# Loads in one queue by due date, mask and zeroing work on GpSimd, and a new hand-written order in a two-layer attention kernel on 8 cores

## The chip, the cores and the metric

The kernel runs on all 8 cores of one Trainium2 chip (two dies of four cores). Each core has TensorE (PE, matmuls), VectorE (DVE), ScalarE (ACT), GpSimd (POOL), SyncE (SP, which here only issues DMAs) and 16 DMA engines. The batch of 64 sequences is split into 8 per core, and the cores don't talk to each other. The metric is the device time of the slowest core in microseconds (us).

## The reference

Two blocks of the same kind run one after the other on `x` of 64 sequences x 64 tokens x 256 channels, both conditioned on `cond` (64 x 512), with 16 heads of 16 channels.

```python
# layer 0: linear attention, key mask
xn = layernorm(x) * scale + bias
q, k, v = xn @ Wq + bq, xn @ Wk + bk, xn @ Wv + bv
k = where(mask0, -inf, k); v = where(mask0, 0, v)
q = softmax(q over a head's channels); k = softmax(k over the tokens)
y = q @ (k^T v)                       # per sequence and head
scale, shift = split(silu(cond) @ film_W + film_b)
x = x + silu(layernorm(y) * (1 + scale) + shift) @ Wo + bo
# layer 1: ordinary attention, additive mask (1 - mask1) * -1e6, values times mask1
xn = layernorm(x) * w + b
att = softmax(q k^T + (1 - mask1) * -1e6)
y = att @ (v * mask1)
x = x + silu(layernorm(y) * (1 + scale) + shift) @ Wo + bo
```

## The kernel before, in words

A core's 8 sequences make 4 tiles (TILES) of 128 tokens, two sequences each. Every step of the two layers is done per tile, t = 0 to 3, and the tiles overlap. All engines are programmed by hand with semaphores. Each engine has a table in `START` (lines 51 to 153) that gives each of its steps, per tile, a place in one common order of 321 places; the engine's program is its own steps sorted by these places, so the table fixes each engine's order, and semaphores alone fix the times. `BANK` (156 to 182) says which of PSUM's 8 banks a step of a tile writes, and `take` (364) makes PE wait until the bank's last reader is done. `FILL` and `WARM_UP` (37, 183) are counts of dummy matmuls on `ones_bf`, whose results nobody reads.

Names that the prediction uses, with their lines. An index behind a name is the tile (k0_0 is k0 of tile 0).

- Loads: SP (337 to 346) loads `first` (x of tile 0, all bias and scale columns, mask1 by columns), `x_rest` (tiles 1 to 3), `by_seq` (cond and mask1 by rows), waits for `wq`, and then loads `film_w0`, `w1` (all weights of layer 1) and `film_w1`. ACT (905 to 909) loads `wk0`, `mask0`, `wq0`, `wv0`, `wo0` in its own queue.
- z_stats, z_rstd, z_norm (683 to 689, 847 to 849): the first layernorm, on DVE, POOL and DVE. x_t0 (433): PE turns the normed tile, ACT applies scale and bias in two halves of 128 channels (`gained`, 914).
- k0 (434 to 444): mask row by a rank-one product, then four products of 128x128; q0 and v0: two products of 128x256 each. k0_max, k0_shift on DVE and k0_e on ACT are the softmax over tokens; q0 (bias on DVE), q0_max, q0 on POOL (871) and q0_e on ACT that over channels. k0_rec and k0_norm finish k.
- qk_t, att0, y0, y_t0, out0: transposes, k^T v, q times that, the turned y, the output product. cond_silu and cond make `cond_t` for `film0` and `film1`.
- mask1 (655 to 666): `split_mask1` on DVE writes the additive mask of layer 1 as three bf16 pieces, five small instructions each waiting for the one before; SP then copies them into 12 rows (348 to 352) that `scores` adds by a small product.
- v1: the values of layer 1 sit in a tile of 128 x 2176 that must be zero but for its blocks; DVE zeroes it at line 670 and sets columns of ones at 674.
- heads (850 to 863) on POOL: small masks of heads, seven short instructions in a chain; masks (864) finishes them.

```python
            sp.dma_start(by_seq_sb[:, :], by_seq).then_inc(by_seq_in, 16)
            sp.wait_ge(wq0_in, 16)
            sp.dma_start(film_w[0][:, :, :], film_w0).then_inc(film_w_in[0], 16)
```

Of the kernel before, what the change touches and what calls it, by code (L numbers as in the profile page):

```python
# [36 lines left out]
WARM_UP = 60  # L37
# [81 lines left out]
    "act": dict(
        v1=(181, 207, 228, 257),  # L120
        x_t0=(7, 19, 25, 50),
        cond=(46,),
        k0_e=(29, 37, 61, 94),
        q0_e=(35, 48, 90, 118),
        qk_t=(59, 69, 104, 133),
        film_row0=(88,),
        film0=(108, 122, 145, 185),
        tanh0=(115, 135, 155, 189),
        x_t1=(151, 173, 204, 233),
        q1=(168, 192, 221, 250),  # L130
        film_row1=(140,),
        probs0=(200, 213, 245, 270),
        probs1=(196, 242, 252, 273),
        probs_t0=(224, 237, 262, 279),
        probs_t1=(217, 264, 266, 282),
        silu_set=(285,),
        film1=(294, 301, 308, 314),
    ),
# [17 lines left out]
BANK = {
    "x_t0": (2, 3, 0, 6),
    "k0": (1, 3, 7, 2),
    "q0": (2, 2, 2, 7),
    "v0": (5, 4, 0, 7),  # L160
    "cond_t": (6,),
    "qk_t": (3, 5, 6, 2),
    "att0": (0, 6, 3, 3),
    "y0": (4, 5, 2, 2),
    "film0": (1,),
    "film_t0": (4,),
    "y_t0": (1, 1, 0, 4),
    "out0": (6, 7, 0, 6),
    "x_t1": (1, 5, 7, 1),
    "k1": (6, 5, 7, 1),  # L170
    "q1": (1, 0, 4, 4),
    "film1": (1,),
    "scores0": (2, 3, 4, 2),
    "film_t1": (7,),
    "scores1": (6, 0, 2, 4),
    "v1": (1, 2, 0, 7),
    "probs_t0": (6, 7, 0, 5),
    "probs_t1": (5, 6, 1, 1),
    "y1": (0, 7, 6, 2),
    "y_t1": (3, 7, 5, 6),  # L180
    "out1": (2, 0, 1, 2),
}
# [17 lines left out]
def build(nc, first, x_rest, by_seq, mask0, wk0, wq0, wv0, wo0, w1, film_w0, film_w1, out):  # L200
    with ExitStack() as ctx:
# [884 lines left out]
```

## Time and profile before

| what | us |
|---|---|
| median of 3 runs (lowest, highest) | 71.65 (71.47 to 71.84) |
| the profiled execution | 71.69 |
| its span on the slowest core (core 5) | 70.0 |
| spans of the other cores | 68.8 to 69.5 |
| PE, DVE, ACT, POOL busy on core 5 | 63.3, 54.7, 46.5, 35.4 |

The span is from the first to the last instruction of one core; 1.7 us of the profiled execution lie outside it. Matmuls are pipelined and their ends are modelled, so a busy PE in the table isn't PE at its peak; idle time in brackets in the timeline is what an engine did not hide. The chain of waits is the path that ended last, followed back from the end.

### The profile page before, as it was taken

What the parts mean: (1) busy time and instruction counts of PE and PEld (TensorE: products, weight loads), DVE (VectorE), ACT (ScalarE), POOL (GpSimd) and SP (SyncE); (2) the same over time, 40 slices, a digit from 0 to 9 for tenths busy, and PEclk for the clock granted to TensorE, in tenths of its full rate; (3) what the DMA queues carried; (4) which work ended last, traced back from release to release, by engine and by line L of the source; (5) the groups of instructions that cost most, each with busy time, mean ns of one, the idle gap of its engine ahead of it and who ended that gap; (6) DMA issues with size and microseconds to landing.
All of it is one profiled execution on the core that took longest, in us unless ns stands there. A gap on an engine that the chain in (4) does not pass through costs nothing.

```text
span 70.0 us, 2242 instructions; the slowest of 8 cores (68.8 to 70.0 us)
## 1 busy us (share of the span) xinstructions
PE 63.3 (90%) x837; PEld 51.9 (74%) x837; DVE 54.7 (78%) x161; ACT 46.5 (66%) x143; POOL 35.4 (51%) x75
## 2 busy tenths in 40 slices
PE   3999799999959999899999999999999999999900
PEld 3999678888744895746897987997898898867600
DVE  2924949779999999796999999997959796964330
ACT  0170408997730969868626996998968998999400
POOL 5005797357954443456464344999990443470000
PEclk9999999999999999999999999999999999999999
DMA  0799899999950000000000000000000000000314
GB/s 0 178 247 241 290 314 331 361 328 318 328 173 6 11 6 2 1 0 0 9 0 0 0 0 9 0 0 0 9 0 0 9 0 0 0 0 1 108 62 143
DMA packets 2093, 6.10 MB, mean 87 GB/s; under 512 B 409, under 2 KB 1049, under 8 KB 1698
## 3 DMA queue, kind: packets, MB, share of 16 engines
q1 hardware_dynamic: 1504, 4.25, 20.0%
q10 hardware_dynamic: 578, 1.71, 7.9%
q8 instruction: 7, 0.11, 0.7%
q14 instruction: 4, 0.03, 0.2%
HBM read 5.41 MB, written 0.52 MB: 85 GB/s over the span
## 4 chain that ended last, share of the span: by engine, by line
PE 66%; DVE 13%; DMA 6%; POOL 4%; issue 3%; ACT 2%; DVEq 0%; POOLq 0%
PE psum L393 13%; PE psum L385 12%; PE psum L379 7%; DMA first_sb<-in_first 6%; PE psum L537 6%; PE psum L570 6%; PE psum L601 5%; PE psum L586 5%; PE psum L404 3%; PE psum L558 3%; PE psum L493 2%; ACT h L926 2%; POOL z_rstd L849 2%; PE psum L412 2%; PE psum L551 1%
## 5 line engine op out<-in xcount | busy, mean ns | idle before, releaser
L917 ACT ACTIVATE x_t<-psum,first_sb 128x128 f32<-128x128 f32 x16 | 6.5, 453 | 5.7 <-PE psum L379 5.6
L393 PE MATMUL psum<-x_t,w_sb 128*128 128x128 f32 x64 | 8.0, 278 | 0.0
L393 PEld LDWEIGHTS psum<-x_t,w_sb 128*128 128x128 f32 x64 | 7.5, 192 | 0.3
L418 PE MATMUL psum<-ones_bf 128*128 128x128 bf16 x60 | 5.9, 293 | 1.1 <-DVE ones_bf L668 1.1
L418 PEld LDWEIGHTS psum<-ones_bf 128*128 128x128 bf16 x60 | 5.7, 139 | 1.1 <-DVE ones_bf L668 1.1
L892 POOL TENSOR_TENSOR v<-v,bias_v 128x512 f32<-128x512 f32 x4 | 4.8, 1196 | 2.7 <-ACT v L976 2.7
L792 DVE TENSOR_REDUCE scores_max<-psum 128x8 f32<-128x512 f32 x8 | 5.3, 682 | 0.7 <-PE psum L558 0.7
L926 ACT ACTIVATE h<-psum,film 128x64 f32<-128x64 f32 x16 | 5.2, 404 | 0.7 <-PE psum L379 0.7
L797 DVE TENSOR_TENSOR scores<-psum,scores_max 128x512 f32<-128x512 f32 x8 | 5.4, 683 | 0.1
L976 ACT ACTIVATE v<-psum,first_sb 64x128 f32<-64x128 f32 x16 | 5.0, 360 | 0.6 <-PE psum L537 0.5
L990 ACT ACTIVATE probs<-scores 128x512 f32<-128x512 f32 x8 | 4.7, 630 | 0.7 <-DVE scores L797 0.6
L947 ACT ACTIVATE k_e<-psum,k_shift 128x64 f32<-128x64 f32 x16 | 4.9, 330 | 0.0
L1010 ACT ACTIVATE h_silu<-psum,film 128x64 f32<-128x64 f32 x16 | 4.8, 388 | 0.0
L997 ACT COPY probs_t<-psum 128x512 f32<-128x512 f32 x8 | 4.4, 591 | 0.3 <-PE psum L570 0.3
L570 PE MATMUL psum<-ident,probs 128*128 128x128 f32 x32 | 4.5, 277 | 0.1
L983 ACT ACTIVATE q<-psum,first_sb 128x128 f32<-128x128 f32 x8 | 2.5, 365 | 2.8 <-PE psum L393 2.8
L537 PE MATMUL psum<-w_sb,x_t 128*64 128x128 f32 x64 | 4.4, 279 | 0.0
L601 PE MATMUL psum<-w_sb,h_silu 128*128 128x256 f32 x16 | 4.3, 391 | 0.1
L874 POOL TENSOR_TENSOR q<-q,q_max 128x256 f32<-128x256 f32 x4 | 2.5, 620 | 3.7 <-DVE q_max L721 3.7
L586 PEld LDWEIGHTS psum<-v,probs_t 128*64 128x64 f32 x128 | 4.0, 138 | 0.5 <-issue 0.3
L586 PE MATMUL psum<-v,probs_t 128*64 128x34 f32 x128 | 4.3, 225 | 0.0
L385 PE MATMUL psum<-wo_sb,h_silu 128*128 128x256 f32 x16 | 4.3, 391 | 0.0
(129 smaller groups left out, 167.2 us busy)
## 6 DMA issues: line engine op xcount, KB each, us to landing
film_w_sb<-in_film_w SPq DMA_DIRECT2D x2, 1024.0 KB, 9.2
w_sb<-in_w SPq DMA_DIRECT2D x1, 1024.0 KB, 9.3
wo_sb<-in_wo ACTq DMA_DIRECT2D x1, 640.0 KB, 9.1
x_rest_sb<-in_x_rest SPq DMA_DIRECT2D x1, 384.0 KB, 5.6
wq_sb<-in_wq ACTq DMA_DIRECT2D x1, 384.0 KB, 6.6
wv_sb<-in_wv ACTq DMA_DIRECT2D x1, 384.0 KB, 7.9
out<-x_rest_sb SPq DMA_DIRECT2D x3, 128.0 KB, 2.4
wk_sb<-in_wk ACTq DMA_DIRECT2D x1, 256.0 KB, 4.5
```

The costliest lines, as they stand in the source:

```text
L385: mm = pe.matmul(dst, x_t[:, k, :], weights[:, k, :], start=(k == 0), stop=(k == HALVES - 1))
L393: mm = pe.matmul(dst[:, c], weights[:, k, c], x_t[:, k, :], start=(fresh and k == 0), stop=(k == HALVES - 1), skip_group_check=not fresh)
L418: pe.matmul(bank("x_t0", 0)[:, 0:P], ones_bf[:, :], ones_bf[:, :], start=True, stop=True)
L537: mm = pe.matmul(bank("v1", t)[T * odd:T * odd + T, s * P:(s + 1) * P], x_t[:, t, k, T * s:T * s + T], wqv1[:, k, c:c + P], start=(k == 0) ...
L570: mm = pe.transpose(bank(f"probs_t{u}", t)[:, c:c + P], probs[:, t % 2, r, half, :, :].rearrange("p o n -> p (o n)"), ident[:, :])
L586: mm = pe.matmul(y1_pairs(t)[c, q, :, :], probs_t[:, t % 2, r, half, c], v1[:, t, s, q, :, :], start=True, stop=True)
L601: mm = pe.matmul(bank("out1", t)[:, 0:D], h_silu[:, t, k, :], wo[1][:, k, :], start=(k == 0), stop=(k == HALVES - 1))
L792: dve.tensor_reduce(scores_max[:, t, 2 * u:2 * u + 2, :], unit_scores(t, u), AX.X, ALU.max).then_inc(scores_max_done[u], 1)
L797: dve.tensor_tensor(scores[:, t % 2, 2 * u:2 * u + 2, :, :, :].rearrange("p b h o n -> p b (h o) n"), unit_scores(t, u), scores_max[:, t, ...
L917: ins = act.activation(x_t[:, t, half, :], ps[:, half * P:(half + 1) * P], ACT.Identity, bias=column(f"norm_bias{layer}", half), scale=col ...
L926: ins = act.activation(h[:, t, half, T * s:T * s + T], part(half, s), ACT.Identity, bias=film[layer][:, 1, half, n:n + 1], scale=film[laye ...
L976: ins = act.activation(v1[n, t, q, :, o, 0:DH], bank("v1", t)[n, q * P:(q + 1) * P].rearrange("p (m c) -> p m c", c=DH), ACT.Copy, scale=m ...
```

## The change

What it does: all eight big loads are issued by SP in one queue, in the order first, wk0, x_rest, wq0, wv0, wo0, film_w0, w1, film_w1, without the wait for wq; ACT issues only mask0 and by_seq. The mask split moves from DVE to POOL. The zeroing of v1 moves from DVE's start to POOL (place 106), the ones from DVE's start to DVE's place 157. The heads chain goes to POOL's first place. ACT signals each half of x_t0 and x_t1, and PE's products wait by half; k0 runs its first-half products for both output halves first. cond is done between x_t0_0 and k0_0. All places of START and all of BANK are new; WARM_UP goes from 60 to 42 dummies and FILL from 14 to 10 before k0_0 and from 8 and 3 to 6 and 2 before y_t1.

```diff
-WARM_UP = 60
+WARM_UP = 42
...
 START = {
     "pe": dict(
-        x_t0=(5, 14, 20, 42),
-        k0=(10, 23, 31, 66),
-        q0=(15, 28, 41, 86),
-        v0=(43, 53, 98, 106),
-        cond=(64,),
-        qk_t=(52, 65, 97, 127),
-        att0=(63, 78, 110, 138),
-        y0=(74, 85, 119, 148),
+        x_t0=(7, 19, 22, 39),
+        k0=(12, 28, 33, 52),
+        q0=(18, 40, 41, 59),
+        v0=(26, 76, 94, 108),
+        cond=(10,),
+        qk_t=(51, 84, 89, 116),
+        att0=(68, 98, 104, 135),
+        y0=(75, 107, 114, 144),
...
     "dve": dict(
-        z_stats=(0, 6, 8, 11),
-        mask0=(4,),
-        z_norm=(2, 12, 16, 36),
-        cond_silu=(56,),
-        mask1=(60,),
+        v1_ones=(157,),
+        b_norm=(97, 124, 137, 170),
+        z_stats=(1, 8, 11, 15),
+        mask0=(2,),
+        z_norm=(5, 17, 20, 37),
+        cond_silu=(6,),
+        cond=(14,),
...
     "act": dict(
-        x_t0=(7, 19, 25, 50),
-        cond=(46,),
-        k0_e=(29, 37, 61, 94),
-        q0_e=(35, 48, 90, 118),
+        x_t0=(9, 25, 30, 46),
+        cond=(4,),
+        k0_e=(34, 50, 57, 86),
+        q0_e=(48, 66, 82, 112),
...
     "pool": dict(
-        heads=(3,),
-        z_rstd=(1, 9, 13, 21),
-        masks=(17,),
-        q0=(30, 45, 80, 113),
+        v1_zero=(106,),
+        mask1=(31,),
+        heads=(0,),
+        z_rstd=(3, 13, 16, 24),
+        masks=(21,),
+        k0_norm=(47, 62, 80, 102),
+        q0=(42, 56, 71, 87),
+        b_rstd=(92, 119, 132, 160),
...
 FILL = {
-    "k0": (14, 0, 0, 0),
-    "y_t1": (0, 8, 3, 0),
+    "k0": (10, 0, 0, 0),
+    "y_t1": (0, 6, 2, 0),
 }
...
             sp.dma_start(first_sb[:, :], first).then_inc(first_in, 16)
+            sp.dma_start(wk0_sb[:, :], wk0).then_inc(wk0_in, 16)
             sp.dma_start(x_rest_sb[:, :, :], x_rest).then_inc(x_rest_in, 16)
-            sp.dma_start(by_seq_sb[:, :], by_seq).then_inc(by_seq_in, 16)
-            sp.wait_ge(wq0_in, 16)
+            sp.dma_start(wq0_sb[:, :], wq0).then_inc(wq0_in, 16)
+            sp.dma_start(wv0_sb[:, :], wv0).then_inc(wv0_in, 16)
+            sp.dma_start(wo0_sb[:, :], wo0).then_inc(wo0_in, 16)
             sp.dma_start(film_w[0][:, :, :], film_w0).then_inc(film_w_in[0], 16)
...
+            def onto_mask(dst, x_t, weights, ready, before):
+                for k in range(HALVES):
+                    pe.wait_ge(ready, before + k + 1)
+                    for half in range(HALVES):
+                        c = slice(half * P, (half + 1) * P)
+                        mm = pe.matmul(dst[:, c], weights[:, k, c], x_t[:, k, :], start=False, stop=(k == HALVES - 1), skip_group_check=True)
+                return mm
...
+                for _ in turn(step, start["v1_ones"]):
+                    dve.wait_ge(v1_zero, 1)
+                    for o in range(2):
+                        n = slice(T * o, T * o + T)
+                        ins = dve.memset(v1[n, :, :, :, o, DH:VB].rearrange("p t s q c -> p (t s q) c"), 1.0)
+                    ins.then_inc(v1_blocks_ready, 1)
...
+                for _ in turn(step, start["mask1"]):
+                    split_mask1()
+                for _ in turn(step, start["v1_zero"]):
+                    pool.memset(v1[:, :, :, :, :, :].rearrange("p t s q o c -> p (t s q o c)"), 0.0).then_inc(v1_zero, 1)
...
-            act.dma_start(wk0_sb[:, :], wk0).then_inc(wk0_in, 16)
             act.dma_start(mask0_i[:, :], mask0.rearrange("s n -> (s n)").unsqueeze(0)).then_inc(mask0_in, 16)
-            act.dma_start(wq0_sb[:, :], wq0).then_inc(wq0_in, 16)
-            act.dma_start(wv0_sb[:, :], wv0).then_inc(wv0_in, 16)
-            act.dma_start(wo0_sb[:, :], wo0).then_inc(wo0_in, 16)
+            act.dma_start(by_seq_sb[:, :], by_seq).then_inc(by_seq_in, 16)
```

## Rows read from the trace of the kernel before

**Rows 1.** Spans and granted clock of two of the cores.
```profile
core 1: 68.9 us, clock 1.000
core 5: 70.0 us, clock 1.000
```

**Rows 2.** Chain that ended last, core 5, in time: start us, us, what.
```profile
0.81 4.33 DMA first_sb<-in_first
...
10.49 0.87 PE psum L385 x4
...
17.28 0.20 DVE by_seq_sb L658
...
19.87 0.04 DVE mask_parts L666
```

**Rows 3.** Core 5's stretches: length; PE, PEld, DVE, ACT, POOL busy; clock; DMA share; GB/s.
```profile
0.00:5.00 5.00, 3.87 (x37) 3.88 (x38) 2.53 (x5) 1.49 (x2) 0.90 (x9) 1.00 0.64 140
5.00:10.00 5.00, 4.40 (x51) 3.88 (x48) 3.29 (x11) 0.81 (x2) 3.33 (x13) 1.00 0.94 274
...
15.00:21.00 6.00, 5.18 (x50) 4.25 (x48) 5.39 (x17) 4.05 (x18) 4.83 (x7) 1.00 0.85 280
...
41.00:46.00 5.00, 5.00 (x81) 4.16 (x80) 4.97 (x11) 4.29 (x13) 3.04 (x5) 1.00 0.01 3
```

**Rows 4.** Timeline of core 5 to tile 1's transpose: start, us, engine, line, tiles [idle before].
```profile
1.13 5.91 PE L418 MATMUL psum<-ones_bf 128*128 128x128 bf16 x60 [1.13 <-DVE ones_bf L668]
...
1.88 0.35 ACTq L907 DMA_DIRECT2D wq_sb<-in_wq  x1
...
5.17 0.43 DVE L683 BATCH_NORM_STATS2 z_stats<-first_sb 128x6 f32<-128x256 f32 x1 [1.10 <-DMA first_sb<-in_first]
...
7.44 0.41 DVE L683 BATCH_NORM_STATS2 z_stats<-x_rest_sb 128x6 f32<-128x256 f32 x1
...
7.90 0.74 POOL L862 TENSOR_TENSOR parity<-parity,head_of 128x2 f32<-128x2 f32 x3
...
8.71 0.28 PE L441 MATMUL psum<-mask_row,ones_bf 128*128 128x256 bf16 x1 [0.19 <-ACT x_t L917]
...
10.05 0.44 PE L379 MATMUL psum<-ident,xn 128*128 128x128 f32 x2 [0.17 <-DVE xn L689]
```

**Rows 5.** Timeline of core 1: the same first statistics and tile 1's transpose.
```profile
4.11 0.43 DVE L683 BATCH_NORM_STATS2 z_stats<-first_sb 128x6 f32<-128x256 f32 x1
...
9.23 0.44 PE L379 MATMUL psum<-ident,xn 128*128 128x128 f32 x2 [0.42 <-DVE xn L689]
```

**Rows 6.** PE's busy us (matmuls), 4 to 5 us: core 5, then core 1.
```profile
4.00:5.00 1.00, 1.00 (x12) 1.00 1.31 232
...
4.00:5.00 1.00, 1.00 (x19) 1.00 0.93 137
```

**Rows 7.** DMA issues of the page: tiles, queue, KB each, median us to landing.
```profile
x_rest_sb<-in_x_rest SPq DMA_DIRECT2D x1, 384.0 KB, 5.6
```

**Rows 8.** ACT's DMA queue from 4.25 to 5.25 us: packets, MB, share.
```profile
q10 hardware_dynamic: 2, 0.01, 4.8%
```

**Rows 9.** Timeline of core 5 around the mask split.
```profile
18.07 1.04 POOL L885 TENSOR_TENSOR bias_v<-wo_sb,first_sb 128x512 f32<-128x512 f32 x1
...
18.19 0.99 DVE L662 TENSOR_TENSOR mask_rest<-by_seq_sb,mask_parts 8x64 f32<-8x64 f32 x1
...
21.07 0.47 PE L493 MATMUL psum<-att,q_t 64*64 64x68 f32 x16 [0.89 <-DVE att L749]
```

**Rows 10.** Groups by line and shape: busy us, mean ns of one.
```profile
L689 DVE TENSOR_SCALAR xn<-x_rest_sb,c_mv,c_rstd 128x256 f32<-128x256 f32 x3 | 2.3, 777 | 0.3 <-POOL c_rstd L849 0.2
L689 DVE TENSOR_SCALAR xn<-x_rest_sb,z_mv,z_rstd 128x256 f32<-128x256 f32 x3 | 1.2, 412 | 0.9 <-POOL z_rstd L849 0.9
...
L839 POOL MEMSET ident<- 128x128 f32 x1 | 0.2, 208 | 0.0
...
L837 POOL MEMSET cond_t<- 128x96 f32 x1 | 0.2, 178 | 0.3 <-POOLq L1080 0.3
```

More of the change, by code:

```diff
@@ new lines @@
+        c_norm=(146, 171, 189, 219),
+        z_stats=(1, 8, 11, 15),
+        mask0=(2,),
+        z_norm=(5, 17, 20, 37),
+        cond_silu=(6,),
+        k0_max=(27, 38, 45, 63),
+        k0_shift=(29, 43, 53, 74),
+        k0_rec=(44, 58, 78, 99),
+        att0_sums=(35, 54, 67, 70),
+        q0=(23, 49, 60, 72),
+        q0_max=(36, 55, 65, 77),
+        cond=(14,),
+        v0=(32, 91, 101, 133),
+        att0=(73, 103, 109, 140),
+        y0_rec=(81, 110, 120, 149),
+        y0=(85, 111, 123, 152),
@@ new lines @@
+        b_stats=(88, 113, 126, 153),
+        b_mv=(90, 117, 129, 156),
+        film0=(93,),
+        silu0=(118, 143, 164, 202),
+        x1=(130, 161, 174, 210),
+        c_stats=(134, 163, 176, 211),
+        c_mv=(136, 165, 182, 215),
+        k1=(166, 194, 226, 248),
+        scores0_max=(180, 205, 240, 261),
+        scores0=(183, 216, 250, 267),
+        film1=(196,),
+        scores1_max=(186, 212, 245, 263),
+        scores1=(190, 222, 252, 270),
+        y1_rec=(233, 274, 289, 296),
@@ L118 @@
+        y1=(235, 277, 292, 299),
+        e_stats=(244, 281, 294, 301),
+        e_mv=(256, 284, 298, 302),
+        e_norm=(279, 293, 304, 310),
+        out=(313, 317, 321, 322),
     ),
     "act": dict(
[L120 to L129 removed]
@@ L130 @@
[L130 to L137, printed above, removed]
+        v1=(188, 208, 246, 260),
+        x_t0=(9, 25, 30, 46),
+        cond=(4,),
+        k0_e=(34, 50, 57, 86),
+        q0_e=(48, 66, 82, 112),
+        qk_t=(64, 95, 96, 122),
+        film_row0=(79,),
+        film0=(105, 131, 145, 192),
@@ L152 @@
+        b_rstd=(92, 119, 132, 160),
+        c_rstd=(138, 168, 184, 217),
+        bias_v1=(147, 225, 236, 255),
+        x1_bias=(172, 198, 220, 232),
+        e_rstd=(273, 286, 300, 306),
     ),
 }
-STEPS = 321
+STEPS = 323
 BANK = {
[L157 to L181, printed above, removed]
+    "x_t0": (3, 6, 1, 2),
+    "k0": (4, 3, 5, 4),
+    "q0": (5, 6, 1, 3),
+    "v0": (2, 1, 1, 7),
+    "cond_t": (5,),
+    "qk_t": (0, 3, 6, 1),
+    "att0": (6, 4, 0, 2),
+    "y0": (6, 3, 2, 2),
+    "film0": (2,),
+    "film_t0": (5,),
+    "y_t0": (6, 0, 6, 7),
+    "out0": (6, 7, 7, 0),
+    "x_t1": (1, 4, 1, 2),
+    "k1": (0, 4, 5, 3),
+    "q1": (2, 0, 1, 2),
+    "film1": (4,),
+    "scores0": (0, 3, 0, 3),
+    "film_t1": (5,),
+    "scores1": (2, 6, 5, 0),
+    "v1": (6, 2, 4, 7),
+    "probs_t0": (0, 7, 6, 0),
+    "probs_t1": (2, 5, 2, 4),
+    "y1": (3, 7, 5, 1),
+    "y_t1": (0, 2, 7, 5),
+    "out1": (0, 3, 2, 0),
@@ L362, in _, with take @@
             last_read = {}
-            def take(step, t, freed, number=1):
+            def take(step, t, freed, number=1, each=1):
                 for n in range(BANK[step][t], BANK[step][t] + number):
@@ L429, in _ @@
                 for t in turn(step, start["x_t0"]):
-                    take("x_t0", t, x_t0_ready)
+                    take("x_t0", t, x_t0_ready, each=HALVES)
                     keep_warm("x_t0", t)
@@ L508, in _ @@
                 for t in turn(step, start["x_t1"]):
-                    take("x_t1", t, x_t1_ready)
+                    take("x_t1", t, x_t1_ready, each=HALVES)
                     keep_warm("x_t1", t)
@@ L729, in _ @@
                         prepare_film(layer)
-                for _ in turn(step, start["mask1"]):
-                    split_mask1()
                 for t in turn(step, start["k0_rec"]):
@@ L912, in _, with gained @@
             act.wait_ge(first_in, 16)
-            def gained(layer, t, ps):
+            def gained(layer, t, ps, ready):
                 for half in range(HALVES):
-                    ins = act.activation(x_t[:, t, half, :], ps[:, half * P:(half + 1) * P], ACT.Identity,
-                                         bias=column(f"norm_bias{layer}", half), scale=column(f"norm_scale{layer}", half))
-                return ins
+                    act.activation(x_t[:, t, half, :], ps[:, half * P:(half + 1) * P], ACT.Identity,
+                                   bias=column(f"norm_bias{layer}", half), scale=column(f"norm_scale{layer}", half)).then_inc(ready, 1)
             def conditioned(layer, t, part):
```

151 lines of the change are left out of this document (58 added, 93 removed).

## The prediction

> **What bounds the kernel now.** I read the cores first, then the chain that ended last, then the engines by stretch, then the timeline where the chain leaves PE. The slowest core is 1.1 us longer than core 1 at the same granted clock [rows 1], so the reader should look for where they part. On core 5 the first statistics start at 5.17 and tile 1's transpose at 10.05 [rows 4]; on core 1 these are 4.11 and 9.23 [rows 5]. The 0.82 us between the two transposes is most of the 1.1 us between the spans: what tile 1's start is late by, the end is late by. The reason is that there is hardly a hole behind it. From 41 to 46 PE is busy for all 5 us and DVE for 4.97 of them [rows 3]. So the time is a start, a nearly closed row of work, and a short tail. Two places are open. One is the start: the chain begins with a load of 4.33 us [rows 2]. The other is the stretch from 15 to 21, where the chain leaves PE for DVE: there the mask split runs from 17.28 to 19.91 [rows 2], PE is busy for 5.18 of 6 us [rows 3], and it stands idle for 0.89 us until DVE has masked att0 [rows 9].
>
> **The start.** Now `first` shares the 16 DMA engines with `wk0` of ACT's queue; in the new kernel nothing big runs beside it. The trace doesn't show `first` alone. The gain lies between 0, if the 4.33 us are all latency, and 1.1 us, the spread between the two cores' first statistics [rows 4, 5], as a measure of what traffic can do to it. I take 0.5, the middle. The statistics of the slow core then start at 4.65. From them to k0_0 the slow core takes 8.71 - 5.17 = 3.5 us [rows 4]. Half of ACT's two-part step (0.8 us on the way) now releases the first products, which takes off 0.4. The 4 fewer dummies there take off nothing, since that ACT step covers them. The cond transposes put in between need by_seq, a tanh on ACT and one product on DVE; if the small loads land by 5.5 these run under the norm and ACT's step, and cost 0. So k0_0 starts at 4.65 + 3.1 = 7.8 and q0_0, now ahead of tile 1, ends at about 9.6 (0.87 for four instructions of this size [rows 2], and as much for k0_0). The 60 dummies take 5.91 us [rows 4], so 42 take some 4.1 to 4.5 and end at 5.2 to 5.6: they no longer hold up a core that has its data early, as they do on core 1.
>
> Tile 1's transpose needs x_rest. In one queue it stands behind first and wk0; by the shapes these are 147 + 256 + 384 KB, 807 with the small loads. The engines have moved 700 KB at 5.0 and go on at 274 GB/s [rows 3], so the last byte passes at 5.0 + 107/274 = 5.4. A landing lags by 0.4 to 0.9, which I estimate from core 5's first at 0.81 + 4.33; so 6.3, against about 7 now (5.6 after its issue) [rows 7]. The upper bound comes from ACT's queue, which moved 2 packets from 4.25 to 5.25 [rows 8] though wq had been issued at 1.88 [rows 4]: a queue can stand for 1 us between loads, which makes it 7.3. The statistics of three tiles and cond take DVE 2 us, so tile 1 is normed at 8.7, before PE asks at 9.6. The heads chain goes too. Its last part on POOL ends at 8.64, while tile 1's statistics began at 7.44 and were done 0.6 later [rows 4], so POOL held tile 1 up for 0.6 us. At POOL's first place the chain runs while POOL waits for data, and costs 0. Tile 1 thus starts 0.45 sooner with 0.87 us more of PE's work behind it: 1.3 us. The bounds are 0.7 (x_rest at 7.3, nothing gained on first) and 1.9 (all 1.1 on first). I take **1.3**. wq (1191 KB in line) lands by the same count at 7.2 to 7.7 and wv at 8.6 to 9.1, and they are asked for at 8.7 and 10. The later loads land about 1 us sooner than now, and cost 0.
>
> **The mask split.** DVE's chain loses 2.6 us [rows 2]; late behind it was v0_1, then att0_0, then y0_0 on PE. What this costs now lies between 0.8, the idle time that the stretch shows [rows 3, 9], and 1.9, since PE's busy time is modelled and covers part of each stop while DVE lost 2.6. I take **1.4**, the middle. On POOL the five instructions cost between 5 x 0.25 = 1.2 us (three of its smallest take 0.74 [rows 4]) and the 2.6 that they took on DVE; I take 1.5, as it is POOL's own row. They stand ahead of q0_0 on POOL, and behind it wait q0_e and qk_t. POOL is through with z_rstd near 10, so q0_0 starts near 11.5, or 12.6. ACT's new order puts x_t0_3 ahead of q0_e_0, and PE reaches x_t0_3 only after v0_0, k0_1 and k0_2, at 9.6 + 0.4 + 3 x 0.9 = 12.7. So the split is covered and costs 0; if that cover goes, 0.5.
>
> **The zeroing of v1.** On DVE it lay under the first load, so taking it away frees nothing on the slow core. On POOL 128 elements take 208 ns and 96 take 178 [rows 10]: 0.94 ns each, 2.1 us for 2176. b_rstd_1 stands behind it. POOL is idle for half of the span, so most of it is hidden; I take **0.2**, between 0 and 1. The ones cost DVE 0.2 us off the path.
>
> The trace also shows that DVE and POOL hinder each other. The same norm instruction takes 412 ns for z and 777 in the mean for c [rows 10], and a subtraction on 8x64 took 0.99 us beside a POOL instruction of 1.04 [rows 9].
>
> The Trainium skill (SBUF — State Buffer, Who interferes with whom) says that the two share a pair of SBUF ports as a lock held for a whole instruction, so that a tensor_scalar or copy on DVE would wait for all of a GpSimd memset. The trace agrees with it as far as rows 9 and 10 go.
>
> **The rest.** Halves for q0, v0, q1 and k1, new banks and the new order of layer 1 I cost at 0, between -0.8 and +0.8: rows 3 leave no hole there to gain from, and each engine's order is redone. DVE sets a ceiling. It is as full as PE in mid-kernel [rows 3], so it can't end sooner by more than the 2.6 us saved and an earlier start of 0.5 to 1: some 3.5.
>
> **Sum.** 1.3 + 1.4 - 0.2 = 2.5 us. The profiled execution took 71.69, so 69.2; from the median of the runs, 71.65, which is the same within their spread, **69.1**.
>
> **The rivals.**
> - *More comes of it.* 1.9 + 1.9 = 3.8, cut by DVE's ceiling to 3.5: 68.1. For it: the chain in front is several waits in a row. Against it: four engines would have to fit at once. Chance 0.12.
> - *Only the start comes.* DVE's stall is replaced by one of ACT, which has k0_e of three tiles, x_t0_3, q0_e and qk_t in a row: 71.65 - 1.3 = 70.3. For it: ACT was busy for 4.05 of 6 us there already [rows 3]. Against it: PE has other tiles' products to do meanwhile. Chance 0.18.
> - *A new wait eats it.* POOL's memset meets a norm of DVE and holds it for its length: 71.65 - 2.5 + 2.1 = 71.3. Small loads that land at 7 would cost about as much, since ACT waits for by_seq and DVE for mask0 ahead of tile 0; the change then doesn't do at the start what it says. For it: rows 10. Against it: no norm of DVE stands between places 97 and 124, and the small loads are first in an empty queue. Chance 0.07.
> - *Slower, by PE's clock.* The granted clock is 1.00 in all rows, the level of 2.4 GHz, but from 4 to 5 us 12 dummies touch the microsecond on core 5 and 19 on core 1 [rows 6]: core 5 still works at half the rate, that of 1.2 GHz, after the same closed row of dummies. With 18 fewer, PE idles before tile 0's transpose. If the rise then comes late, real work runs at half rate, and each us costs 0.5. It turns the change slower when the low level lasts beyond 7 + 2 x (2.5 + 0.4) = 12.8; at 14 it costs 3.5 and gives 72.6. Against it: an idle time of 0.89 us in mid-kernel [rows 9] is followed by matmuls at the full rate. Chance 0.08.
>
> The Trainium skill (TensorE: Matmul & The Clock Gate, What's actually happening) says that the throttled state is the default and that activity releases it; rows 6 agree with a release during the warm-up.
>
> **How the numbers follow.** The forecast (68.3 to 70.0) has 0.55. With the first two rivals, faster by over 0.5%, about what a measurement of this kernel can tell from no change, has 0.85; within 0.5% is the third, 0.07; slower 0.08. The range goes from 67.8, just under the ceiling's case, to 71.0, the start alone with the unknown 0.8 of the rest nearly against it.
>
> **What would show it.** Right: tile 1's transpose at 8.8 to 9.7 with q0_0 before it; y0_0 near 18.5 where it was 21.07, with no idle time over 0.5 before it; POOL takes up tile 1 as soon as its statistics are done. Wrong: first as late as before; x_rest after 7.3; k0_0's four-instruction groups at twice 0.87 us; a norm of 1 us or more beside the memset; ACT as PE's releaser from 12 to 25. The forecast falls above all if layer 1's new order opens holes in the closed row behind 34 us.

## The result, and the profile after

The changed kernel takes 71.80 us (median of 20 runs, 71.48 to 73.86), the kernel before on the same chips 71.42 us (20 runs, 71.01 to 71.92). The ratio is 1.0047, with a 95% interval of 1.0027 to 1.0067: 0.3 us slower, where 2.5 us faster had been forecast. (Some executions of either kernel are slow ones, with one die at a lower granted clock, and the ratios leave them out; in this profiled execution core 1 had a lower clock for a while, so that core 5, the core read before, and core 3 are read here, both at 1.000.)

The cores of the profile after: span and mean granted clock.

```profile
core 0: 70.5 us, clock 1.000
core 1: 70.3 us, clock 0.976
...
core 3: 69.2 us, clock 1.000
...
core 5: 69.7 us, clock 1.000
```

Core 5 by stretch, in the columns of [rows 3]:

```profile
5.00:10.00 5.00, 4.42 (x38) 3.54 (x36) 3.12 (x11) 0.81 (x2) 2.31 (x6) 1.00 1.03 298
10.00:15.00 5.00, 4.58 (x32) 3.85 (x31) 3.61 (x14) 3.11 (x14) 3.96 (x12) 1.00 0.99 300
15.00:21.00 6.00, 5.84 (x65) 4.20 (x64) 4.25 (x19) 4.65 (x24) 3.09 (x6) 1.00 0.85 307
...
26.00:31.00 5.00, 4.28 (x54) 2.31 (x53) 4.74 (x15) 2.80 (x10) 3.04 (x8) 1.00 0.00 0
31.00:36.00 5.00, 4.64 (x46) 3.92 (x47) 4.71 (x15) 2.91 (x10) 3.18 (x7) 1.00 0.02 5
36.00:41.00 5.00, 4.95 (x80) 3.97 (x79) 4.96 (x12) 3.02 (x10) 3.09 (x6) 1.00 0.00 0
41.00:46.00 5.00, 4.61 (x78) 3.93 (x77) 4.18 (x14) 4.55 (x14) 1.53 (x2) 1.00 0.02 3
```

From 15 to 21 us TensorE (PE) is now busy for 5.84 us instead of 5.18 and the vector engine (DVE) for 4.25 instead of 5.39 [rows 3]: the mask split is gone from DVE and the hole ahead of y0_0 with it. But from 41 to 46 us, where PE had no hole, it now has 0.39 us of them, and from 26 to 36 us 1.08 us (0.37 before). The same core's timeline (start us, us, engine, line, tiles, [idle before and releaser]) shows where the start went:

```profile
3.91 0.43 DVE L675 BATCH_NORM_STATS2 z_stats<-first_sb 128x6 f32<-128x256 f32 x1 [2.56 <-DMA first_sb<-in_first]
...
7.60 0.27 PE L457 MATMUL psum<-mask_row,ones_bf 128*128 128x256 bf16 x1
...
9.01 1.10 PE L391 MATMUL psum<-wq_sb,x_t 128*128 128x256 f32 x4 [0.24 <-issue]
9.94 0.83 PE L383 MATMUL psum<-ident,xn 128*128 128x128 f32 x4
11.18 0.48 PE L391 MATMUL psum<-wv_sb,x_t 128*128 128x256 f32 x1 [0.41 <-DMA wv_sb<-in_wv]
...
13.28 0.72 POOL L887 TENSOR_TENSOR q<-q,q_max 128x256 f32<-128x256 f32 x1
...
14.57 0.80 ACT L927 ACTIVATE x_t<-psum,first_sb 128x128 f32<-128x128 f32 x2 [1.52 <-PE psum L383]
15.27 0.41 ACT L961 ACTIVATE q_e<-q 128x256 f32<-128x256 f32 x1
...
20.12 0.47 PE L507 MATMUL psum<-att,q_t 64*64 64x68 f32 x16
```

The first statistics start at 3.91 us (5.17 in [rows 4]), k0_0 at 7.60 (8.71). Tile 1's transpose comes at 9.94, hardly sooner than 10.05, v0_0 waits for wv, and y0_0 starts on PE at 20.12 (21.07 in [rows 9]): 0.95 us sooner, of the 2.5 forecast.

Core 5 was the latest core before, so it flatters the change. Over the seven cores other than core 1, tile 1's transpose starts at 9.91 us in the mean against 9.48 before, that is later, since q0_0 now stands ahead of it, and y0_0 starts on PE 0.6 us sooner. What comes behind y0_0 has become longer: from y0_0 to a core's last instruction it is 48.9 us before (70.0 - 21.07 on core 5) and 49.6 now (69.7 - 20.12); over all cores 48.7 in the mean (48.6 to 49.0) against 49.7 (49.6 to 49.9). So a lead of 0.6 us is there at 20 us, and 1.0 us is lost behind it. The chain that ended last on core 3 (start us, us, what) shows in whose hands:

```profile
1.72 5.55 DMA x_rest_sb<-in_x_rest
...
13.86 0.81 ACT x_t L927 x2
14.67 0.30 ACT q_e L961
14.97 2.39 ACT k_e L956 x16
...
27.24 0.81 DVE yn L681
...
30.85 1.08 DVE xn L681
...
35.91 0.82 DVE xn L681
```

Before, the chain began with `first` and lay mostly on PE. Now it begins with x_rest on this core, and with wv on core 5 and on core 0, the slowest, where wv landed at 11.1 and 11.7 us. It lies on ACT from 13.86 to 17.36, and from 25 to 43 us almost wholly on DVE. Its norms take 0.81, 1.08 and 0.82 us there, where the same instruction took 0.41 for z [rows 10].

### The profile page after: what moved, and what is told of

Its sections match the earlier page's. It is cut to its first block, busy times and chain, and to the rows that moved or that the text cites. A ratio compares the mean times of both kernels' runs of the same rounds, so it can differ in the third digit from the quotient of the medians.

```text
span 70.5 us, 2190 instructions; the slowest of 8 cores (68.6 to 70.5 us)
## 1 busy us (share of the span) xinstructions
PE 62.0 (88%) x812; PEld 50.5 (72%) x812; DVE 51.8 (73%) x155; ACT 46.0 (65%) x143; POOL 37.6 (53%) x81
## 4 chain that ended last, share of the span: by engine, by line
PE 29%; DVE 28%; ACT 16%; DMA 13%; issue 6%; SPq 2%; POOL 1%; ACTq 0%
DMA wv_sb<-in_wv 13%; PE psum L391 6%; PE psum L613 5%; ACT k_e L956 3%; DVE scores_max L788 3%; PE psum L383 3%; DVE xn L681 3%; DVE k_par L781 3%; ACT probs_t L1006 3%; DVE scores L793 3%; PE psum L410 3%; PE psum L401 3%; PE psum L495 2%; ACT probs L999 2%; DVE yn L681 2%
## 5 line engine op out<-in xcount | busy, mean ns | idle before, releaser
L435 PE MATMUL psum<-ones_bf 128*128 128x128 bf16 x42 | 4.7, 313 | 1.1 <-DVE ones_bf L667 1.1
L435 PEld LDWEIGHTS psum<-ones_bf 128*128 128x128 bf16 x42 | 4.4, 150 | 1.1 <-DVE ones_bf L667 1.1
L391 PE MATMUL psum<-wv_sb,x_t 128*128 128x256 f32 x16 | 4.4, 399 | 0.9 <-DMA wv_sb<-in_wv 0.9
L391 PE MATMUL psum<-wq_sb,x_t 128*128 128x256 f32 x16 | 4.0, 384 | 0.6 <-DVE cond_t L691 0.6
## 6 DMA issues: line engine op xcount, KB each, us to landing
film_w_sb<-in_film_w SPq DMA_DIRECT2D x2, 1024.0 KB, 15.5
```

The costliest lines, as they stand in the source:

```text
L391: mm = pe.matmul(dst, x_t[:, k, :], weights[:, k, :], start=(k == 0), stop=(k == HALVES - 1))
L435: pe.matmul(bank("x_t0", 0)[:, 0:P], ones_bf[:, :], ones_bf[:, :], start=True, stop=True)
```

## The experiments

Kernels that ran together shared one chip and the runs of before, and a ratio is to these. Before took 71.4 to 71.8 us on the different chips, so kernels are compared by their ratios. "Before" and "changed" below are the two kernels of the case. "x_rest at" is the start of tile 1's first statistics, the mean over the 8 cores of a profile; it is 6.98 in before (6.56 to 7.44) and 7.38 in the changed kernel (6.88 to 7.95).

### The loads and the start

**a_cond_early** moves one instruction of DVE, the copy of `cond_t`, ahead of the statistics that wait for x_rest, since q0_0 writes the bank that `cond_t` had held:

```diff
-        cond=(14,),
+        cond=(7,),
```

> The changed kernel with one place moved: DVE copies cond_t before the statistics of tiles 1 to 3 instead of between them. In the changed kernel q0_0 writes the bank that cond_t held, and stood idle for 0.15 to 0.6 us behind that copy, which stood behind x_rest. Theory 'start' (the gain was lost to waits before 15 us): this wait goes, q0_0 starts at 8.4 to 8.6 instead of 9.3 on core 0, and since what is late at the start is late at the end, the time falls by 0.3 to 0.7 us to about 71.3. Theory 'order' (the new order gives DVE no lead by 21 us and DVE then sets the pace): the wait goes but the time moves by less than 0.3.

72.13 us, ratio 1.0066 (1.0037 to 1.0096). On core 0 of the changed kernel PE stood 0.55 us ahead of q0_0, and the profile puts that down to the copy; in a_cond_early it stands 0.84 (core 0's timeline, the changed kernel and then a_cond_early, with the issue of wq's load and its time to landing):

```profile
9.29 1.10 PE L391 MATMUL psum<-wq_sb,x_t 128*128 128x256 f32 x4 [0.55 <-DVE cond_t L691]
```

```profile
2.25 0.43 SPq L345 DMA_DIRECT2D wq_sb<-in_wq  x1
...
9.01 1.10 PE L391 MATMUL psum<-wq_sb,x_t 128*128 128x256 f32 x4 [0.84 <-issue]
```

```profile
wq_sb<-in_wq SPq DMA_DIRECT2D x1, 384.0 KB, 6.7
```

wq landed at 2.25 + 6.7 = 8.9 us, and q0_0 follows 0.1 behind it, on this and on all other cores of a_cond_early. In the changed kernel it is the same on cores 0, 3, 4 and 5: on core 0 the copy had ended at 8.67, wq landed at 9.20 and q0_0 started at 9.29. So the profile's releaser is wrong there. The bank's wait is not what costs, since wq comes no sooner. x_rest landed later here than in any other profile, in the mean of the cores, and was used at 7.77.

**a_warm60** is the changed kernel with 60 dummy matmuls, **a_two_queues** gives ACT the small loads and then wk, wq, wv and wo, SP `first` and x_rest, and **b_new_loads** is before with nothing but the changed loads.

```diff
a_warm60, to the changed kernel
-WARM_UP = 42
+WARM_UP = 60
a_two_queues, to the changed kernel (SP keeps first, x_rest and what follows wo)
-            sp.dma_start(wk0_sb[:, :], wk0).then_inc(wk0_in, 16)
...
             act.dma_start(by_seq_sb[:, :], by_seq).then_inc(by_seq_in, 16)
+            act.dma_start(wk0_sb[:, :], wk0).then_inc(wk0_in, 16)
...
b_new_loads, to before (and the same for wq0, wv0 and wo0)
             sp.dma_start(first_sb[:, :], first).then_inc(first_in, 16)
+            sp.dma_start(wk0_sb[:, :], wk0).then_inc(wk0_in, 16)
             sp.dma_start(x_rest_sb[:, :, :], x_rest).then_inc(x_rest_in, 16)
...
-            act.dma_start(wk0_sb[:, :], wk0).then_inc(wk0_in, 16)
             act.dma_start(mask0_i[:, :], mask0.rearrange("s n -> (s n)").unsqueeze(0)).then_inc(mask0_in, 16)
+            act.dma_start(by_seq_sb[:, :], by_seq).then_inc(by_seq_in, 16)
```

> The changed kernel with 60 dummies instead of 42. Theory 'clock': on core 1 of the profiled run PE stood for 1.6 us after its dummies, and its matmuls then fell to half rate at 7.7 for 3.4 us; with 60 dummies no core does so, the slow runs above 72.2 go and the median falls by 0.1 to 0.3. Rival: the dummies hold tile 0's transpose until 7.0 on cores whose rate rises late, and the time rises by 0.3 to 0.6.

> The changed kernel with the loads in two queues again: SP first and x_rest, then (after wq) the late ones; ACT mask0, by_seq, wk0, wq0, wv0, wo0. Theory 'loads': one queue moves the same bytes no sooner, so x_rest was not earlier (7.3 on core 0) and wv came after 11.5; with two queues wv lands near 10.2 and x_rest near 6.9, first again at 4.1 to 5.2; the wait of v0_0 goes on the slow core (1.0 us) and the time falls by 0.2 to 0.6. If first's gain of 0.8 us was worth something, it rises by as much instead.

> The kernel before with only the loads of the change. The prediction's count (first 0.5 earlier, x_rest at 6.3) would give 0.4 to 0.6 us less, near 70.9. Theory 'loads': x_rest lands at 6.9 to 7.4 as before, the heads chain on POOL still stands in front, and the time is within 0.3 of 71.4.

a_warm60: 72.49 us, 1.0109 (1.0074 to 1.0143), so that the shorter warm-up is worth 0.4 us to the changed kernel, by the ratios (1.0109 against 1.0047). a_two_queues: 72.42 us, 1.0069 (1.0027 to 1.0111). x_rest came sooner, at 6.69, but on core 3 k0_0 waited for wk and v0_0 for wv:

```profile
7.71 0.27 PE L454 MATMUL psum<-mask_row,ones_bf 128*128 128x256 bf16 x1 [0.29 <-DMA wk_sb<-in_wk]
...
10.96 0.48 PE L388 MATMUL psum<-wv_sb,x_t 128*128 128x256 f32 x1 [0.55 <-DMA wv_sb<-in_wv]
```

b_new_loads: 72.44 us, 1.0085 (1.0054 to 1.0116), with x_rest at 7.67. The changed loads alone make the kernel before 0.6 us slower. They were meant to gain, and x_rest had been forecast to land at 6.3.

**a_x_second** changes the order of two loads in SP's queue:

```diff
             sp.dma_start(first_sb[:, :], first).then_inc(first_in, 16)
-            sp.dma_start(wk0_sb[:, :], wk0).then_inc(wk0_in, 16)
             sp.dma_start(x_rest_sb[:, :, :], x_rest).then_inc(x_rest_in, 16)
+            sp.dma_start(wk0_sb[:, :], wk0).then_inc(wk0_in, 16)
```

> The changed kernel with x_rest ahead of wk0 in the one queue. Theory 'loads': x_rest third in the queue landed at 6.9 to 8.0, 0.4 to 0.7 later than before; second, it lands near 6.5, tile 1 is normed 0.8 earlier, and the time falls by 0.4 to 0.8 against the changed kernel, to a ratio near 0.995. wk0 then lands near 6.5 as well, before k0_0 asks at 7.6. If wq and wv as the fourth and fifth loads set the pace, nothing is gained (ratio 1.005).

71.86 us, 1.0009 (0.9983 to 1.0034): 0.3 us better than the changed kernel, with intervals that touch, and no better than before. x_rest is used at 6.2, but wk, now third, landed at 6.7 to 8.0 us, so that k0_0 came no sooner.

**a_old_loads** is the changed kernel with before's loads.

```diff
             sp.dma_start(first_sb[:, :], first).then_inc(first_in, 16)
-            sp.dma_start(wk0_sb[:, :], wk0).then_inc(wk0_in, 16)
             sp.dma_start(x_rest_sb[:, :, :], x_rest).then_inc(x_rest_in, 16)
+            sp.dma_start(by_seq_sb[:, :], by_seq).then_inc(by_seq_in, 16)
...
+            act.dma_start(wk0_sb[:, :], wk0).then_inc(wk0_in, 16)
             act.dma_start(mask0_i[:, :], mask0.rearrange("s n -> (s n)").unsqueeze(0)).then_inc(mask0_in, 16)
```

> The changed kernel with the loads of before (x_rest second in SP's queue, by_seq third; wk0, mask0, wq0, wv0, wo0 from ACT). Theory A (the loads took about 0.6 us, and everything else in the changed kernel returns it at most): ratio 0.993 to 0.999, x_rest's statistics at 7.0 us on the mean instead of 7.4. Theory B (the new order of the engines is itself what loses, and needs the new loads): ratio 1.000 to 1.010, since by_seq then comes late for the tanh of the condition at ACT's fourth place and wk0 from ACT.

75.32 us, 1.0551 (1.0521 to 1.0581). The sign is the second theory's, the size neither's. by_seq comes late, the tanh at ACT's fourth place waits for it, and behind it stands x_t0 of tile 0, at 7.67 us (core 3's timeline, then its stretches in the columns of [rows 3]):

```profile
6.53 0.41 PE L381 MATMUL psum<-ident,xn 128*128 128x128 f32 x2 [1.16 <-DVE xn L679]
7.13 0.63 ACT L944 ACTIVATE cond_tanh<-by_seq_sb 8x512 f32<-8x512 f32 x1 [2.41 <-DMA by_seq_sb<-in_by_seq]
```

```profile
6.00:7.00 1.00, 0.41 (x2) 0.20 (x2) 0.38 (x1) 0.00 (x0) 0.00 (x0) 1.00 0.88 242
7.00:8.00 1.00, 0.00 (x0) 0.00 (x0) 0.20 (x1) 0.86 (x2) 0.00 (x0) 1.00 0.98 353
8.00:9.00 1.00, 0.47 (x4) 0.47 (x4) 0.96 (x4) 0.45 (x2) 0.00 (x0) 0.60 0.96 283
9.00:10.00 1.00, 1.00 (x12) 0.98 (x12) 0.93 (x6) 0.00 (x0) 0.81 (x3) 0.50 0.75 248
...
13.00:14.00 1.00, 1.00 (x5) 0.71 (x4) 0.04 (x1) 0.00 (x0) 0.77 (x4) 0.50 1.07 360
```

PE, busy for 0.41 us and then not at all, falls to the lower of its two levels (1.2 GHz, 0.50 in the clock's column) and works at half rate until 15 us, with tile 0's products among that work. It is what the prediction's clock rival described, from another wait than it named. The new order needs the small loads early. What share of the 5.5% is the clock's and what share the wait's was not taken apart.

### The mask split

**b_mask_pool** is before with the split's five instructions on GpSimd (POOL) at place 60, **b_heads** is before with the heads chain at POOL's first place, **b_mask_heads** has both.

```diff
     "dve": dict(
-        mask1=(60,),
     "pool": dict(
+        mask1=(60,),
-        heads=(3,),
+        heads=(0,),
```

> The kernel before, with the mask split alone moved to POOL (place 60 of its order; nothing else is changed). In the changed kernel the split takes POOL 1.6 us. The step of the prediction (1.4 us gained in the stretch from 15 to 32 us, 0.8 to 1.9): y0_0 starts 0.8 us or more earlier relative to x_t0_1, and the time falls by 0.8 to 1.4. Rival: DVE's order or ACT is next in line and the hole stays: less than 0.4.

> The kernel before, with POOL's heads chain put first. By the prediction POOL held tile 1's variance up for 0.6 us on core 5, where statistics and chain met; this goes, and the time falls by 0.3 to 0.6 on the slow core. Rival: on the other cores x_rest lands at 6.6 to 7.1 and only part was held up: 0.1 to 0.3.

> Both moves together in the kernel before, its loads, its zeroing and its order kept. If the moves are what is good in the change and the loads and the new order take it back, this is the version that beats both kernels: 1.0 to 1.9 us under before. If the moves free time that no later step can use, it is within 0.4 of before.

b_mask_pool: 71.72 us, 0.9994 (0.9961 to 1.0026). b_heads: 71.57 us, 0.9977 (0.9947 to 1.0006). b_mask_heads: 71.42 us, 0.9965 (0.9936 to 0.9994). The split alone gives nothing, and with the heads chain 0.3%, although y0 of tile 0 on DVE is 1.0 us sooner on core 0 (20.49 against 21.50 us). y0 of tile 1 comes at 22.82 against 22.86. Core 0's timeline of b_mask_pool shows what lies between:

```profile
20.20 0.73 POOL L897 TENSOR_TENSOR x_rest_sb<-x_rest_sb,wo_sb 128x256 f32<-128x256 f32 x1
20.49 0.41 DVE L741 TENSOR_TENSOR y<-psum,q_rec 128x256 f32<-128x256 f32 x1
20.82 1.27 DVE L698 TENSOR_TENSOR k_maxb<-k_max,first_sb 128x4 f32<-128x4 f32 x1
20.89 0.60 POOL L878 TENSOR_TENSOR k_e<-k_e,k_rec 128x256 f32<-128x256 f32 x1
...
21.46 0.61 POOL L874 TENSOR_TENSOR q<-q,q_max 128x256 f32<-128x256 f32 x1
```

An addition on 128x4, 0.15 us elsewhere, starts beside the end of one POOL instruction, takes 1.27 us and ends with the second of the two that follow. The split has made POOL 1.0 us late, and so brought those two beside it. The next two kernels test this.

**b_mask31_heads** is b_mask_heads with the split at place 31, right behind q0_0 on POOL (place 30 in before's order), where POOL had been idle for 1.77 us; **b_mask_bias_late** is b_mask_pool with two other POOL instructions moved out of the way instead.

```diff
-        mask1=(60,),
+        mask1=(31,),
```

```diff
-        x_bias=(62, 71, 165, 205),
+        x_bias=(62, 84, 165, 205),
-        bias_v1=(67, 208, 227, 238),
+        bias_v1=(144, 208, 227, 238),
```

> The kernel before with the mask split on GpSimd and the heads chain first, as in b_mask_heads, but the split at place 31 of GpSimd's order, where GpSimd stood idle for 1.77 us (12.3 to 14.1 us on core 0), instead of place 60. Theory A (lock): in b_mask_pool the vector engine's 128x4 add k_maxb took 1.27 us instead of 0.15 because GpSimd's k_e and q products (two SBUF inputs each), 1.0 us late behind the split, ran beside it. With the split in the gap these two run when they did before, k_maxb of tile 3 takes under 0.5 us, y0 of tile 1 comes 0.6 to 1.0 us sooner than in the kernel before, and the time falls to a ratio of 0.985 to 0.992. Theory B (the vector engine's queue or TensorE is the bound from 21 us on anyway): y0 of tile 1 gains under 0.3 us and the ratio stays at 0.995 to 1.000.

> b_mask_pool (the split on GpSimd at place 60, heads chain as before), with two GpSimd instructions that nobody needs soon moved behind: bias_v1 of tile 0 from place 67 to 144 and the x bias of tile 1 from place 71 to 84. Theory A (lock): GpSimd is through with the k_e product of tile 2 about 1.7 us sooner, k_maxb of tile 3 takes under 0.5 us, y0 of tile 1 comes 0.6 to 1.0 us sooner, ratio 0.985 to 0.992. Theory B: as b_mask_pool, 0.997 to 1.002. If k_maxb is short and the ratio is still near 1, the lock closed only a gap that another wait would have closed.

b_mask31_heads: 70.26 us, **0.9846** (0.9819 to 0.9872). k_maxb is short and y0 of tile 1 1.03 us sooner (core 0):

```profile
20.48 0.41 DVE L741 TENSOR_TENSOR y<-psum,q_rec 128x256 f32<-128x256 f32 x1
20.81 0.15 DVE L698 TENSOR_TENSOR k_maxb<-k_max,first_sb 128x4 f32<-128x4 f32 x1
...
21.83 0.42 DVE L741 TENSOR_TENSOR y<-psum,q_rec 128x256 f32<-128x256 f32 x1
```

One place number is worth 1.2% (0.9965 to 0.9846). b_mask_bias_late: 71.04 us, 0.9969 (0.9941 to 0.9997), a miss for the size. k_maxb fell to 0.28 us and y0 of tile 1 came at 22.30 on core 0, 1.0 us sooner than before in the mean of the cores, but bias_v1, at its new place, now met a norm:

```profile
30.94 1.03 POOL L885 TENSOR_TENSOR bias_v<-wo_sb,first_sb 128x512 f32<-128x512 f32 x1
...
31.00 1.12 DVE L676 TENSOR_SCALAR xn<-first_sb,c_mv,c_rstd 128x256 f32<-128x256 f32 x1
```

**b_mask31_heads_x2** has in b_mask31_heads the loads of a_x_second: first, x_rest, wk, wq, wv and wo from SP, mask0 and by_seq from ACT.

> b_mask31_heads with the changed kernel's loads, x_rest ahead of wk0: all large loads in SP's queue, the mask and by_seq from ACT. If the loads' order is worth what the first statistics gain (z_stats of tile 1 at 6.2 instead of 7.0 us on the mean) and the order of before needs wv only at 16 us, it is 0.2 to 0.5 us faster than b_mask31_heads; if wk0, third in the queue, holds k0 of tile 0 up, it is the same or up to 0.5 us slower.

70.19 us, 0.9832 (0.9800 to 0.9864), the same as b_mask31_heads, though x_rest's statistics start at 6.42 on all cores (DVE comes to them only then; x_rest had landed at 4.6 to 6.2).

### The norms beside POOL

**a_norm_waits** adds three conditional waits to the changed kernel, for four norms. POOL issues a rstd, and DVE's norm and POOL's next instruction are then released together; here POOL first waits for the norm.

```diff
                 for t in turn(step, start["bias_v1"]):
+                    if t == 0:
+                        pool.wait_ge(norm_done["c"], 1)
                 for t in turn(step, start["x_bias"]):
+                    if t == 1:
+                        pool.wait_ge(norm_done["b"], 2)
                 for t in turn(step, start["x1_bias"]):
+                    if t in (0, 2):
+                        pool.wait_ge(norm_done["c"], t + 2)
```

> The changed kernel; GpSimd additionally waits for the norm that its rstd has released before it starts one of four bias instructions (x bias of tile 1, bias_v1 of tile 0, bias of x1 of tiles 0 and 2), so that these no longer run beside the vector engine's norms of 0.81, 1.12, 0.82 and 0.81 us (0.38 to 0.41 alone). Theory A (the lock is on the path): all four norms take about 0.4 us, the time falls by 0.4 to 1.2 us, ratio 0.988 to 0.999. Theory B (the vector engine only moves its idle time, the loss of the lead is TensorE's order): the norms are short and the ratio stays at 1.002 to 1.008.

71.03 us, **0.9917** (0.9885 to 0.9949), against 1.0047: 1.3%, or 0.9 us, from four norms, which all take 0.41 us now. From y0_0 on PE to the end it is 48.6 us in the mean, where the changed kernel took 49.7 and before 48.7: the whole of what was lost behind y0_0 comes back. The same place on core 3, first the changed kernel, then a_norm_waits:

```profile
27.18 0.72 POOL L910 TENSOR_TENSOR x_rest_sb<-x_rest_sb,wo_sb 128x256 f32<-128x256 f32 x1
27.24 0.81 DVE L681 TENSOR_SCALAR yn<-y,b_mv,b_rstd 128x256 f32<-128x256 f32 x1
...
28.20 0.41 PE L383 MATMUL psum<-ident,yn 128*128 128x128 f32 x2 [0.47 <-DVE yn L681]
```

```profile
27.26 0.41 DVE L681 TENSOR_SCALAR yn<-y,b_mv,b_rstd 128x256 f32<-128x256 f32 x1
...
27.82 0.73 POOL L914 TENSOR_TENSOR x_rest_sb<-x_rest_sb,wo_sb 128x256 f32<-128x256 f32 x1 [0.59 <-DVE yn L681]
27.82 0.41 PE L383 MATMUL psum<-ident,yn 128*128 128x128 f32 x2
```

**a_x2_norm_waits** has a_x_second's order of loads as well; **b31_norm_waits** and **b31_x2_norm_waits** have two such waits in before's order.

```diff
                 for t in turn(step, start["bias_v1"]):
+                    if t == 2:
+                        pool.wait_ge(norm_done["c"], 4)
                 for t in turn(step, start["x_bias"]):
+                    if t == 2:
+                        pool.wait_ge(norm_done["c"], 2)
```

> a_norm_waits with x_rest ahead of wk0 in SP's queue. If late x_rest and the lengthened norms are separate causes, it is faster than a_norm_waits by what a_x_second was faster than the changed kernel (0.2 to 0.4 us); ratio 0.984 to 0.996 by theory A, 0.998 to 1.003 by theory B. If one cause covers the other, it is the same as the better of the two.

> b_mask31_heads with two such waits: x bias of tile 2 behind the norm of x1 of tile 1, bias_v1 of tile 2 behind that of tile 3 (norms of 0.81 and 1.12 us at 33.4 and 45.7 us on core 3). Theory A: both norms take about 0.4 us and it is 0.2 to 0.8 us faster than b_mask31_heads. Theory B: TensorE has work queued there (5.00 of 5.00 us busy from 31 to 36 us), so the two norms are covered and it is the same within 0.2 us; it could be slower by up to 0.4 us if the v1 adds queued behind the second wait come late for the attention of layer 1.

> b_mask31_heads_x2 with the same two waits: by theory A 0.2 to 0.8 us faster than b_mask31_heads_x2 (ratio 0.972 to 0.980), by theory B the same (0.981 to 0.985).

a_x2_norm_waits: 71.05 us, 0.9894 (0.9855 to 0.9933), not told apart from a_norm_waits. b31_norm_waits: 70.20 us, 0.9803 (0.9767 to 0.9838), 0.3 us better than b_mask31_heads by the ratios, with intervals that overlap and the same spans (67.8 us in the mean of the cores of either profile), so that no gain is shown. b31_x2_norm_waits: 70.18 us, **0.9798** (0.9769 to 0.9826), the lowest ratio of all, 1.4 us under before; it is not told apart from the other three kernels with the split behind q0_0 (0.9803 to 0.9846).

## Why the prediction was wrong

Two steps failed: the landings that the start was built on, and the rest of the new order, put at 0. By y0_0 the change had 0.6 us in the mean where 2.5 had been forecast, and behind y0_0 it lost 1.0.

**The reading of the bound** held. What a core's start is late by, its end is late by, in the new order too: the time from y0_0 to the end is the same on all cores within 0.5 us, before and after the change. But it has grown from 48.7 to 49.7 us.

**The start, 1.3 us.** The part on `first` held, and more: its statistics started at 3.91 on core 5 where 4.65 had been forecast, and k0_0 at 7.60 instead of 7.8. The step that failed is that one queue brings x_rest at 6.3, wq at 7.2 to 7.7 and wv at 8.6 to 9.1, from the bytes ahead of each. x_rest was used at 7.38 in the mean, 0.4 later than in before. wq landed at 8.9 on core 5 and wv at 11.1, against 8.5 and 10.2 in before, where q0_0 started at 10.3 and v0_0 at 15.5 and neither waited. The new order asks for both earlier, and they land no earlier. So q0_0 was to end at 9.6 and ended at 10.1, and wv, counted at no cost, held v0_0 up for 0.41 us on core 5 and 0.86 on core 0. b_new_loads shows the loads alone as a loss of 0.6 us. For x_rest its place decides: third behind wk it was used at 7.4 to 7.8 in five profiles, second in the same queue at 6.2 to 6.75 in four, second with large loads in ACT's queue at 6.7 to 7.3 (a_old_loads aside, where DVE stood behind ACT's tanh).

**The mask split, 1.4 us** (0.8 to 1.9). In before's order it gave nothing at place 60 and, with the heads chain, 1.1 us right behind q0_0; alone in the new order it was not measured. "So the split is covered and costs 0" held in the changed kernel. The split took POOL 1.8 us (11.41 to 13.18 on core 5, estimated 1.5), and q0_0 on POOL started at 13.28, not 11.5 to 12.6, but it was done at 14.00, and ACT began x_t0_3, which stands ahead of q0_e, at 14.57 and q0_e right behind it at 15.27. What failed is when PE comes to x_t0_3: at 14.15 and not 12.7, by the late end of q0_0, the wait for wv, and 1.0 us for each of v0_0, k0_1 and k0_2 where 0.9 had been counted. y0_0, forecast near 18.5, came 1.6 late, about as much. ACT's row of x_t, q_e and k_e that follows (3.5 us on core 3) is the second rival's picture. What the prediction left out of the split shows in before's order: it asked who waits for POOL's results behind the split, and not which DVE instructions its delayed work would then run beside.

**The zeroing of v1, 0.2 us.** It took POOL 1.92 us (2.1 estimated). The DVE instructions that ran beside it kept their length (att 0.42, y 0.42). No norm stood beside it, so the third rival's memset did not happen; four short bias instructions held norms up instead. Taking it off DVE was worth more than the nothing forecast: in b_new_loads, which keeps it there, DVE comes to the first statistics at 4.1 us on every core, and in the changed kernel at 3.1 to 4.1.

**The rest, 0 with 0.8 on both sides.** This step decided the sign. The new order puts a bias instruction of POOL directly behind each of four rstd, and the norms that follow take 0.81, 1.12, 0.82 and 0.81 us. They cost 0.9 us by a_norm_waits, and without them the changed kernel is faster than before (0.9917). The order of before had two such norms itself (0.81 us at 35.41 and 1.12 at 47.60 on core 5), and there two such waits gained nothing that the runs can tell. Rows 10 had the price in them, 777 ns in the mean against 412, and the prediction spent it only on the memset. What is left can be bounded: a_x2_norm_waits and b31_x2_norm_waits have the same loads and no such bias instruction beside a norm, and differ by 0.9894 - 0.9798, or 0.7 us. By their profiles, core 1 left out, 0.4 of it is there at y0_0 and 0.2 comes behind. Whether banks, halves, places, the zeroing or the split's place (ahead of q0_0 on POOL in the one, behind it in the other) makes this was not taken apart, and stays open; a_warm60 speaks against the warm-up.

**DVE's ceiling** was no use as it was set. It counted what DVE was freed of. From 26 to 41 us DVE is busy for 14.4 of 15 us in the changed kernel (4.74 + 4.71 + 4.96 on core 5; 13.7 before), and part of that is waiting inside the lengthened instructions, which counts as busy.

**The clock rival** did not happen at the full size in the changed kernel. Core 1 alone, where PE was idle for all of 5 to 6 us, fell to 0.50 from 8 to 10 us (0.976 in the mean of its span); a_old_loads shows the whole mechanism, on all cores.

The Trainium skill (SBUF — State Buffer, Who interferes with whom) says that a DVE instruction with two SBUF inputs contends with a GpSimd instruction that reads SBUF but not with one that only writes it, that copies and tensor_scalar in a two-port mode contend too, and that whoever issues first has the shared pair for the whole instruction. The runs agree at each point that they touch. The four norms start 0.06 to 0.13 us behind a POOL instruction and end 0.15 us behind its end, k_maxb with its two SBUF inputs is held over two POOL instructions in a row, and PSUM readers (att, y) beside POOL keep their 0.42 us. Whether a memset on POOL would hold a norm no run here shows, since no norm stood beside it.

The Trainium skill (TensorE: Matmul & The Clock Gate, What's actually happening) says that the throttled state is the default and activity releases it. The stretches of a_old_loads agree: 0.50 after PE was idle, still 0.50 while it was busy again from 9 to 15 us, and 0.98 in the stretch from 15 to 16.

## What to carry to other kernels

Before an order asks for a load sooner, see that it lands sooner; a queue's order moves one load ahead at the price of another. Before moving work to GpSimd, list for each of its instructions that reads SBUF what the vector engine does at that time. A norm released by GpSimd's own rstd starts together with whatever GpSimd does next, so let GpSimd wait for the norm, or put work there that nobody races; whether that pays depends on where the norm stands (0.9 us in the new order, nothing shown in before's). Read a short instruction that grew, not only idle time: an engine held inside an instruction is counted as busy. And when one engine is relieved, follow the gain tile by tile (here y0 of tile 0, then of tile 1) to the point where it ends, as in b_mask_pool the instruction that ate it stood right there. A releaser in the profile whose end lies well before the start it is named for is the wrong one: look for a load that landed.

## What the runs showed of the hardware that I had not expected

- A 128x4 addition on DVE (b_mask_pool) took 1.27 us beside the end of one POOL instruction and two more of 0.60 and 0.61 us, against 0.15 alone.
- The place in a DMA queue counts. x_rest third in SP's queue, behind wk, was used at 7.38 us in the mean (the changed kernel), second at 6.2 (a_x_second). In before's order, third with nothing large in ACT's queue it was used at 7.67, second with wk in ACT's queue at 6.98. On core 0 the engines moved 160 and 99 GB/s from 3 to 5 us with the former loads and 377 and 166 with the latter. Core 0's stretches of b_new_loads, then of before, in the columns of [rows 3]:

```profile
3.00:4.00 1.00, 1.00 (x13) 1.00 (x11) 0.77 (x3) 0.18 (x1) 0.00 (x0) 1.00 0.93 160
4.00:5.00 1.00, 1.00 (x12) 1.00 (x11) 0.68 (x3) 0.00 (x0) 0.17 (x1) 1.00 1.16 99
```

```profile
3.00:4.00 1.00, 1.00 (x13) 1.00 (x11) 0.77 (x3) 0.73 (x1) 0.00 (x0) 1.00 1.21 377
4.00:5.00 1.00, 1.00 (x12) 1.00 (x11) 0.62 (x3) 0.75 (x2) 0.00 (x0) 1.00 0.95 166
```

- Sooner statistics of tile 1 are no sooner end by themselves: 6.42 us on all cores in b_mask31_heads_x2, against 6.97 in the mean of b_mask31_heads, gave no time that the intervals can tell.
